# Last tile's first 64 samples with samples stationary in layer 1, one layer 2 moved a block earlier, idle products left out

### Which function is being tuned?

```python
e = jnp.stack([tbl_0[ids[:, 0]], ..., tbl_31[ids[:, 31]]], axis=1)   # 2048 samples x 32 fields x 256
z = einsum('bnd,bmd->bnm', e, e)[:, iu, ju]                          # 496 pairs i < j
h = concatenate([z, dense_ctx], axis=1)                              # 496 + 16 = 512
h = maximum(h @ W_top1 + b_top1, 0.0)                                # 512 -> 512
h = maximum(h @ W_top2 + b_top2, 0.0)                                # 512 -> 256
y = h @ W_top3                                                       # 256 -> 1
```

### What does the change do?

Layer 2 of tile 13 goes from the start of block 30 (behind its first unit) to the end of block 29 (behind its last unit). One of the two idle products (`spin`) at u = 2 of block 30 and those at u = 5, u = 6 of block 30 and u = 3 of block 31 go. The first 64 samples of the last tile are computed like its halves: samples stationary, 64 columns per strip and two strips, then copied by VectorE and summed with a new matrix `fold2`, which VectorE makes at the start. They stand at u = 4 of block 31, where a quarter of the old layer 1 stood; the other quarters, at u = 5 and behind the loop, go. ScalarE's rectifications follow the three sums in order.

```diff
-        ps_partial = [ps_wide[:, :], ps_flat[0]]
+        ps_partial = [ps_row, ps_wide[:, :], ps_flat[0]]
...
-            def first_layer1(m0, m1):
-                if m0 == 0:
+            def partial_layer1(i):
+                if i == 0:
                     pe.wait_ge(pairs_ready, BLOCKS - 1)
                     pe.wait_ge(late_pairs_ready, 2)
                     pe.wait_ge(dense_loaded[(TILES - 1) % 2], 16 * TILES // 2)
                     pe.wait_ge(hidden1_ready, TILES - 1)
-                for m in range(m0, m1):
-                    for c in range(KC):
-                        last = pe.matmul(ps_first_l1[m], w1_sb[:, c, m * P:(m + 1) * P],
-                                         first(pairs[(TILES - 1) % 2][:, c, :]), start=(c == 0), stop=(c == KC - 1))
...
+                else:
+                    pe.wait_ge(half_pairs_ready, 2 * i)
+                width = BLOCK if i == 0 else N_FIELDS
+                strips = P // width
                 for c in range(KC):
-                    j = c % QUAD
+                    j = c % strips
+                    last = pe.matmul(ps_partial[i][width * j:width * (j + 1), :],
+                                     part(pairs[(TILES - 1) % 2][:, c, :], i), w1_sb[:, c, :],
+                                     start=(c < strips), stop=(c >= KC - strips))
...
-                    if t >= 4 and t % 2 == 0 and u == 0:
+                    if 4 <= t < BLOCKS - 2 and t % 2 == 0 and u == 0:
                         layer2((t - 4) // 2)
+                    if t == BLOCKS - 3 and u == 6:
+                        layer2(TILES - 3)
...
                         if u == 2:
-                            spin(2)
+                            spin(1)
...
-                        if u >= 5:
-                            spin(1)
...
-                        if u == 3:
-                            spin(1)
                         if u == 4:
                             half_gram(0)
-                            first_layer1(0, 1)
+                            partial_layer1(0)
                         if u == 5:
                             layer3(TILES - 2)
-                            first_layer1(1, 2)
-            partial_layer1(0)
+            partial_layer1(1)
             half_gram(1)
-            first_layer1(2, 3)
             sum_layer1(0)
-            partial_layer1(1)
-            first_layer1(3, M1C)
             sum_layer1(1)
+            partial_layer1(2)
+            sum_layer1(2)
             last_layer2()
```

More of the change, by code:

```diff
@@ L98, in dlrm_tower @@
         fold = sb("fold", [P, N_FIELDS])
+        fold2 = sb("fold2", [P, BLOCK])
         minus_identity = sb("minus_identity", [P, P], F32R)
@@ L119, in dlrm_tower @@
         ps_flat = [ps_turn[k][:, :, :, :].rearrange("p h s f -> p (h s f)") for k in range(TURNS)]
-        ps_first_l1 = [ps_l1[:, :, :].rearrange("p m b -> p (m b)")[:, BLOCK * m:BLOCK * (m + 1)] for m in range(M1C)]
-        ps_partial = [ps_wide[:, :], ps_flat[0]]
+        ps_row = ps_l1[:, :, :].rearrange("p m b -> p (m b)")
+        ps_partial = [ps_row, ps_wide[:, :], ps_flat[0]]
         ps_g = ps_gram[(BLOCKS - 1) % 2][:, :, :].rearrange("p g k -> p (g k)")
-        ps_sum = [[ps_g[:, N_FIELDS * m:N_FIELDS * (m + 1)] for m in range(M1C)],
+        ps_sum = [[ps_row[:, BLOCK * m:BLOCK * (m + 1)] for m in range(M1C)],
+                  [ps_g[:, N_FIELDS * m:N_FIELDS * (m + 1)] for m in range(M1C)],
                   [ps_flat[1 + m // 2][:, N_FIELDS * m:N_FIELDS * (m + 1)] for m in range(M1C)]]
-        partial = [stage[1][:, :, :, :].rearrange("p h s j -> p (h s j)")[:, H1 * half:H1 * (half + 1)] for half in range(2)]
+        partial = [stage[1][:, :, :, :].rearrange("p h s j -> p (h s j)")[:, H1 * i:H1 * (i + 1)] for i in range(3)]
         ps_low = [ps_l1[0:VP, :, :].rearrange("p m b -> p (m b)"), ps_pick[0:VP, :, :].rearrange("p h s -> p (h s)")]
@@ L151, in dlrm_tower, with part @@
         stored = [sem(f"stored{p}") for p in range(2)]
[L153 to L157, removed]
+        def part(x, i):
+            return x[:, 0:BLOCK] if i == 0 else x[:, BLOCK + N_FIELDS * (i - 1):BLOCK + N_FIELDS * i]
         block = ctx.enter_context(nc.Block())
@@ L358, in first_layer1, with sum_layer1 @@
                     pe.wait_ge(hidden1_ready, TILES - 1)
-                for m in range(m0, m1):
-                    for c in range(KC):
-                        last = pe.matmul(ps_first_l1[m], w1_sb[:, c, m * P:(m + 1) * P],
-                                         first(pairs[(TILES - 1) % 2][:, c, :]), start=(c == 0), stop=(c == KC - 1))
[L363 to L367, removed]
+                else:
+                    pe.wait_ge(half_pairs_ready, 2 * i)
+                width = BLOCK if i == 0 else N_FIELDS
+                strips = P // width
                 for c in range(KC):
-                    j = c % QUAD
-                    last = pe.matmul(ps_partial[half][N_FIELDS * j:N_FIELDS * (j + 1), :],
-                                     part(pairs[(TILES - 1) % 2][:, c, :], half), w1_sb[:, c, :],
-                                     start=(c < QUAD), stop=(c >= KC - QUAD))
+                    j = c % strips
+                    last = pe.matmul(ps_partial[i][width * j:width * (j + 1), :],
+                                     part(pairs[(TILES - 1) % 2][:, c, :], i), w1_sb[:, c, :],
+                                     start=(c < strips), stop=(c >= KC - strips))
                 last.then_inc(partial_done, 1)
-            def sum_layer1(half):
-                pe.wait_ge(partial_ready, half + 1)
-                pe.wait_ge(fold_ready, 1)
+            def sum_layer1(i):
+                pe.wait_ge(partial_ready, i + 1)
+                pe.wait_ge(fold_ready, 2)
                 for m in range(M1C):
-                    last = pe.matmul(ps_sum[half][m], partial[half][:, m * P:(m + 1) * P], fold[:, :],
-                                     start=True, stop=True)
+                    last = pe.matmul(ps_sum[i][m], partial[i][:, m * P:(m + 1) * P],
+                                     fold2[:, :] if i == 0 else fold[:, :], start=True, stop=True)
                 last.then_inc(summed, 1)
             def last_layer2():
-                pe.wait_ge(hidden1_ready, TILES)
-                pe.wait_ge(last_hidden1_ready, 3)
+                pe.wait_ge(last_hidden1_ready, 4)
                 pe.wait_ge(score_ready, TILES - 1)
@@ L562, in _ @@
             regroup_half_upper(1)
-            act.wait_ge(summed, 1)
             act.wait_ge(l2_done, TILES - 1)
[L565 to L578, removed]
+            for i in range(3):
+                act.wait_ge(summed, i + 1)
+                for m in range(M1C if i < 2 else M1C // 2):
+                    rectified = act.activation(part(hidden1[:, m, :], i), ps_sum[i][m], ACT.Relu, bias=b1_sb[:, m:m + 1])
+                rectified.then_inc(last_hidden1_ready, 1)
         @block.vector
@@ L638, in regroup_half, with take_partial @@
                 last.then_inc(half_pairs_ready, 1)
-            def take_partial(half):
-                dve.wait_ge(partial_done, half + 1)
-                dve.tensor_copy(partial[half], ps_partial[half]).then_inc(partial_ready, 1)
+            def take_partial(i):
+                dve.wait_ge(partial_done, i + 1)
+                dve.tensor_copy(partial[i], ps_partial[i]).then_inc(partial_ready, 1)
             for p in range(2):
@@ L665, in _ @@
                 folded.then_inc(fold_ready if j == QUAD - 1 else fold_step, 1)
+            dve.tensor_tensor(fold2[:, :], identity[:, 0:BLOCK], identity[:, BLOCK:P], ALU.add).then_inc(fold_ready, 1)
             for t in range(1, BLOCKS):
@@ L683, in _ @@
             regroup_half(0)
+            take_partial(0)
             take_score(TILES - 2)
-            take_partial(0)
+            take_partial(1)
             regroup_half(1)
[L687 to L690, removed]
+            take_partial(2)
+            dve.wait_ge(summed, 3)
+            for m in range(M1C // 2, M1C):
+                last = dve.tensor_scalar(part(hidden1[:, m, :], 2), ps_sum[2][m], b1_sb[:, m:m + 1],
                                          0.0, ALU.add, ALU.max)
```

### Where does the old version spend its time?

The page is one execution under the profiler, slowest core; times in us unless marked ns, Lnnn a source line. Parts: engine busy times, 40 slices in busy tenths (PEclk is TensorE's granted clock), DMA queues, the critical chain, the costliest instruction groups (busy, mean ns, idle before and its releaser), DMA issues.

```text
span 605.8 us, 24947 instructions
## 1 busy us (share of the span) xinstructions
PE 528.5 (87%) x11450; PEld 464.4 (77%) x11450; DVE 277.2 (46%) x604; ACT 217.3 (36%) x423; POOL 432.1 (71%) x463
## 2 busy tenths in 40 slices
PE   1458998999989898998899989998988898998997
PEld 0234795998979797887888788887968788796776
DVE  2002753827454555536354554626455461715143
ACT  1223234344333434333333433342343333333442
POOL 6776577777777777777777777777777777777720
PEclk9999999999999999999999999999999999998999
DMA  5588453343434343433434343343434333333310
GB/s 145 190 232 229 122 151 108 110 126 108 124 107 122 111 125 110 124 109 106 124 108 122 111 125 109 109 126 108 122 108 122 110 108 110 110 107 108 106 47 1
DMA packets 26411, 72.10 MB, mean 119 GB/s; under 512 B 8426, under 2 KB 9338, under 8 KB 25680
## 3 DMA queue, kind: packets, MB, share of 16 engines
q0 software_dynamic: 21888, 59.80, 35.1%
q1 hardware_dynamic: 4420, 10.72, 5.7%
HBM read 70.48 MB, written 0.01 MB: 116 GB/s over the span
## 4 chain that ended last, share of the span: by engine, by line
PE 65%; DMA 13%; POOL 12%; issue 7%; ACT 1%; DVE 1%; SPq 0%
PE ps_l L327 18%; PE ps_turn L243 15%; DMA rows<-in_table,index 13%; POOL rows L230 12%; PE ps_gram L294 12%; PE ps_pick L272 6%; PE ps_pick L274 6%; PE ps_l L341 2%; PE ps_l L258 1%; PE ps_l L361 1%; PE ps_pick L258 1%; PE ps_l L349 1%; DVE pairs L604 0%; PE ps_wide L281 0%; PE ps_gram L311 0%
## 5 line engine op out<-in xcount | busy, mean ns | idle before, releaser
L230 POOL DMA_INDIRECT rows<-in_table,index x456 | 431.3, 946 | 147.3 <-issue 116.4
L461 ACT COPY cols<-ps_turn 128x512 f32<-128x512 f32 x221 | 128.3, 589 | 324.1 <-PE ps_turn L243 323.6
L604 DVE COPY pairs<-ps_gram 32x112 f32<-32x112 f32 (+1 forms) x484 | 181.5, 375 | 128.6 <-PE ps_gram L294 122.4
L243 PE MATMUL ps_turn<-identity,rows 128*128 128x128 f32 x912 | 148.0, 291 | 53.1 <-DMA rows<-in_table,index 52.3
L243 PEld LDWEIGHTS ps_turn<-identity,rows 128*128 128x128 f32 x912 | 102.4, 145 | 74.0 <-DMA rows<-in_table,index 51.2
L294 PE MATMUL ps_gram<-cols 128*32 128x32 f32 x7936 | 109.6, 201 | 18.8 <-issue 17.2
L294 PEld LDWEIGHTS ps_gram<-cols 128*32 128x32 f32 x7936 | 90.0, 111 | 44.4 <-issue 39.7
L591 DVE TENSOR_TENSOR one_hot<-ps_wide,row_number 125x2048 fp32r<-125x2048 f32 x28 | 63.9, 2281 | 122.8 <-ACT ps_wide L478 102.5
L272 PE MATMUL ps_pick<-one_hot,table_hi 125*128 125x256 f32 x448 | 114.3, 293 | 0.4 <-ACT stage L482 0.4
L327 PE MATMUL ps_l<-pairs,w_sb 128*128 128x128 f32 x960 | 109.9, 276 | 0.7 <-DVE score L623 0.7
L274 PE MATMUL ps_pick<-one_hot,table_lo 125*128 125x256 f32 x448 | 109.6, 283 | 0.0
(11 more groups left out here) (68 smaller groups left out, 144.4 us busy)
## 6 DMA issues: line engine op xcount, KB each, us to landing
rows<-in_table,index POOLq DMA_INDIRECT x456
pick_id<-in_pick_ids SPq DMA_DIRECT2D x14, 250.0 KB
w_sb<-in_w_t SPq DMA_DIRECT2D x1, 2048.0 KB, 23.5
cols<-in_tbl SPq DMA_DIRECT2D x2, 1000.0 KB
stage<-in_tbl SPq DMA_DIRECT2D x2, 1000.0 KB
w_sb<-in_W_top SPq DMA_DIRECT2D x1, 512.0 KB, 26.7
pairs<-in_dense_t SPq DMA_DIRECT2D x16, 8.0 KB, 2.1
scores<-score SPq DMA_DIRECT2D x16, 0.5 KB
```

Source lines behind the costliest of these rows:

```text
L230: pool.indirect_dma_start(out=rows[x % ROWS][:, k, :], out_offset=None, in_=table, in_offset=bass.IndirectOffsetOnAxis(ap=index[:, t, i:i ...
L243: last = pe.transpose(ps_turn[x % TURNS][:, h, SPG * k:SPG * (k + 1), :], rows[x % ROWS][:, k, h * P:(h + 1) * P], identity[:, :])
L461: act.copy(cols[t % COLS][:, :, :, FPU * u:FPU * (u + 1)], ps_turn[x % TURNS][:, :, :, :]).then_inc(cols_ready, 1)
L604: last = dve.tensor_copy(pairs[n % 2][N_FIELDS * q:N_FIELDS * (q + 1), c0:KC, per * j + s0:per * j + s0 + FQ] .rearrange("p c g -> p g c") ...
```

### How fast was the old version?

| what | value |
|---|---|
| time, median of 3 | 605.2 us (604.75 to 606.4) |
| profiled execution, its own time and its span | 607.6 us, 605.8 us |
| TensorE (PE) busy | 528.5 us, 87% |
| GpSimd (POOL) busy, last gather issued at | 432.1 us, 579.1 us |
| PE busy in 548 to 551 us of the span | 0.44 of 3.00 us |
| granted TensorE clock, 548 to 551 / 551 to 554 / 554 to 557 / 557 to 560 us | 1.00 / 0.71 / 0.72 / 1.00 |
| PE busy in 579 to 599 us | 20.00 of 20.00 us |
| regrouping of the last half block on VectorE (from 592.61 us) | 2.15 us |

### What happened to the run time?

The kernel needs nearly the same time, 0.45% less.

The changed kernel takes 603.38 us (median of 13, 601.56 to 604.53), the kernel before 605.65 us beside it (median of 13, 604.26 to 608.39): a ratio of 0.9955, 95% interval 0.994 to 0.9971, which is 1.8 to 3.6 us. It is faster by 0.45%; 599.2 us had been predicted, so some 2.3 of the 6.4 us arrived. The profiled execution of the changed kernel took 603.46 us, near its median. That of the kernel before, on which the prediction rests, took 607.6 us, about 2 us over its median.

The account below looks back on a forecast made before the run. Gathers set the pace to about 550 us, then TensorE's order does. Lag removed 4.4 plus swap 2.0 makes 6.4 us off 605.2 us, rounded down for short waits to 599.2 us, range 597.6 to 602.2 us.

Parts of the forecast that it names:

- the idle products: Those removed at u = 5, u = 6 and u = 3 free more than the remaining 1.2 us of TensorE's lag.
- TensorE is 4.4 us late: Last block: fifth unit's gathers land at about 578.1 us, but TensorE transposes it at 582.47 us.
- two parts of the change take that away: Moved layer 2 and removed idle products together recover TensorE's lag; the gathers cap both at about 4.4 us.
- the moved layer 2: Tile 13's layer 2 fills a 2.56 us gather wait; block 29's gram and what follows come some 3.2 us earlier.
- rounded down for short waits: Allowance on the whole sum: 6.4 us off 605.2 us, rounded down to the forecast of 599.2 us.
- The swap, 2.0 us predicted: Tail: four quarters, 7.9 us, replaced by a 3.8 us product and 1.03 us sum; 3.0 us freed, 1 taken back.
- 602.5 us for strips that don't overlap: Case for the last tile's two-strip product: without overlap 3.8 us come back and the time ends near 602.5 us.
- The four quarters of the old layer 1: Tail products of the last tile, 1.97 us each: removing them takes 7.9 us off TensorE.
- 1 us back: Part of the swap's 3.0 us lost because TensorE then waits for the last regrouping, 2.15 us by the table.
- The rival by the clock: Pauses before the last units lower the clock; tail of some 15 us runs slow, about 609 us; slower: 0.04.

### Why was the prediction wrong?

**The main cause of the measured outcome.** The changed kernel was faster by 2.3 us (603.38 against 605.65) and, in a second set of runs, by 2.1 us (603.15 against 605.23). The larger part comes from taking the first 64 samples of the last tile with samples stationary. This shortens the stretch from the end of the last half gram (the products of the last 32 samples) to the last layer 2 from 8.05 to 6.61 us, 1.44 us, in every one of the four traces with it against the four without; with this part alone the kernel took 603.58 us against 604.98. What is left, 0.7 to 0.9 us, falls to the idle products by elimination: leaving them out by themselves brought 604.05 against 605.23 us, and the last half gram then ended 10.34, 11.29 and 11.51 us behind the start of the last gather in three traces, against 11.60 to 11.65 in three with them, 0.6 us earlier on the mean (one more trace of each kind, with a late gather, is left out here). The split between the parts rests on the traces: each part's timed ratio alone has an interval that holds 1 (0.9962 to 1.0006, and 0.9969 to 1.001), and two sets of runs of the unchanged kernel lay 0.7 us apart. The moved layer 2 by itself brought no gain that shows: 605.75 against 604.98 us (0.9987 to 1.0028).

**The step that failed: "TensorE is 4.4 us late", and two parts of the change take that away.** The prediction found that TensorE transposes the fifth unit of the last block 4.4 us after its gathers have landed, and took all of that off the time, by layer 2 of tile 13 moved into a gather wait and by the idle products left out. The lag was read from one execution, which was not a usual one. There a gather came late, TensorE waited 2.56 us for it, and its granted clock was then 0.71 on average (551 to 554 us), so that layer 2 of tile 13 took 3.22 us. In the second trace of the unchanged kernel the same gather lands 2.7 us after its issue (issued at 545.31, its transposes' weights loaded at 548.00) instead of 4.04, TensorE waits for nothing but 0.19 us of a weight load, layer 2 takes 2.05 us at full clock, and the fifth unit is 1.54 us behind the last gather instead of 3.39. So 1.85 us of the 4.4 belonged to that execution. Of the other 2.5 us the second trace of the changed kernel shows 0.9 taken away (the fifth unit 0.62 us behind the last gather), and 0.3 us of gain at the end of the last half gram. The warning was there: the profiled execution took 607.6 us, its kernel's median was 605.2.

**Within that step, the moved layer 2.** It was to run in the 2.56 us wait. Where the wait doesn't exist, the move only reorders a list on which TensorE is busy anyway; with the move alone, the fifth unit stayed 1.54 us behind the last gather. In the four traces with layer 2 in its old place the wait was 2.56, 0.52, 0.29 and 0.19 us, the last two of a weight load alone. In the first trace of the changed kernel the gather was late again, 4.37 us, the move filled the wait up to 0.81 us, and the last half gram ended 9.66 us behind the last gather, the shortest of all (the idle products were out there too). So the move can fill such a wait, but the wait comes and goes between executions.

**Within that step, the idle products.** Three of them, 2.6 us, were on the list, as said. What they gave back by themselves was about half, 1.2 us by the medians: 0.81 us is now a wait for the evacuation of the last unit of block 30, and the pause inside the gram of block 30 was 1.77 us with them out, 1.00 with them in. The 0.4 us by which the sum was rounded down for short waits had to cover all of that.

**The swap, 2.0 us predicted, 1.44 us measured.** The two strips overlap, as said: 3.65 us for 16 records in strips 64 columns wide (3.8 expected), where 16 such records one after another would take about 6.9 us (an idle product of two takes 0.86). So the prediction's 602.5 us for strips that don't overlap did not come about. (599.2 and 3.8 make 603.0; 602.5 goes by the sum before it was rounded.) The Trainium skill, TensorEngine Tiling (Array Packing), section Performance Considerations, names this exchange of the stationary and the streaming operand with two column tiles for 64 and four for 32; the traces agree: the product in two strips takes 1.90 times the 1.92 us of that in four. Two terms were mis-sized. The four quarters of the old layer 1 were counted by the length of their records, 7.9 us; but from the start of a quarter to that of the product behind it there are only 1.81 to 1.84 us, 7.3 us in all (592.50 to 594.33, for one). By the same measure the new product takes 3.6 and its sum 0.9 us, so 2.8 us were freed and not 3.0. And "1 us back" was 1.13 us and more: behind the last half gram TensorE waits 0.32 us for the regrouping, and also 0.81 us for VectorE to copy the last partial result, which the old order had covered with a quarter of layer 1. Of the 1.6 to 1.7 us that this leaves, 1.44 arrived; the rest is spread over small gaps. Ahead of the last half gram the swap gains nothing: that half gram ends 11.65 us behind the last gather with the swap alone, 11.60 without.

**The rival by the clock** (without the idle products TensorE pauses, the clock falls and the tail runs at the low level, 609 us) named a fall that does occur, but had its cause, price and place wrong for the tail. The last layer 2 ran partly at half clock in three of eight traces (3.64, 3.56 and 3.18 us instead of 2.05), twice in kernels with the old tail and all idle products, so it does not take the change to bring it about; the three pauses ahead of it in the third (0.32, 0.81 and 0.56 us) stand in two other traces as well, where it ran at full clock. It costs 1.1 to 1.6 us when it happens. Once, with the idle products out, the clock did fall at a pause ahead of the last units (2.05 us, inside the gram of block 30), and layer 2 of tile 14 took 2.47 us instead of 1.95. What makes the clock fall in the last layer 2 stays open.

Also open is why the last gather itself starts anywhere from 576.87 to 579.08 us: the two traces of the unchanged kernel alone are 1.26 us apart (579.08 and 577.82). The whole spread is as large as the gain, and runs of the unchanged kernel reach from 602.56 to 608.39 us.

### What carries over to other kernels?

Before a sum is built on a wait or a slow stretch of one trace, compare that execution's own time with the median: if it is longer by about as much as the wait, the wait may belong to that execution and not to the kernel. Moving work on an in-order engine gains only if there is a wait to fill in the usual execution; work that is taken away gains only up to the next wait that it had covered, here an evacuation and a copy. Distances from a common event, such as the last gather, compare two traces better than absolute times where the common start differs from run to run.

### What did the hardware show that was not expected?

Inside the unbroken run of short gram products of block 30 TensorE stops for 0.78 to 2.05 us at one place, with no wait on a semaphore that the trace shows ("issue"). Over an execution such pauses in the gram add up to between 17.2 us in 22 places (the unchanged kernel; 20.1 us in 23 in its second trace) and 24.7 us in 26 (the kernel without the idle products). The pause in block 30 was 1.00 to 1.51 us in the four traces with the idle products and 0.78 to 2.05 us in the four without, too few to say that less work ahead makes it longer.

The Trainium skill, Runtime: NRT & Kernel Launch, section Instruction fetch mechanics, has each engine's instruction memory refilled in blocks of 16 KiB; the traces agree. The profile page of this kernel has 90 instruction packets with 1.47 MB, 16 KB each. In all eight traces together there are 184 such pauses in the gram, and each ends 1.1 to 1.6 us after a 16 KB packet of the instruction queue has ended (2.2 to 3.1 us after it began), each after a packet of its own. Counted in TensorE's recorded instructions, any two of these pauses in one trace lie a multiple of 256 apart. And the place moved with the code: with the idle products in, the pause stands ahead of the last 66 records of that half of the gram; with them out, ahead of the last 60, 6 records later, as three idle products of two records each are gone ahead of it. So these pauses are at the refills of TensorE's instructions, and not at a place in the work. Most refills stay hidden: 20 to 26 of the 90 packets stand behind such a pause.

In one trace of the changed kernel with its tail kept busy, the granted clock fell at a pause of 2.05 us, in a stretch in which TensorE was busy 1.95 of 4.00 us (0.81 on average there, 0.77 in the next 4 us); at a pause of 1.77 us in a like stretch (2.21 of 4.00 us, the kernel without the idle products) it stayed at 1.00. And in the last layer 2 of the unchanged kernel it fell behind 4 us in which TensorE was busy throughout (591 to 595 us, at 1.00) and a wait of 0.60 us. No rule follows from these three.
